# Routing of a mixture-of-experts layer moved into the preceding sequence stage, by groups of chunks and a table of slots in HBM

### Which function is being tuned?

```python
# u: (2, 2048, 256); 4096 tokens in all
zxbcdt = u @ in_proj_w                       # z 512, xBC 768, dt 8
xBC = silu(conv4(xBC) + conv_bias); dt = softplus(dt + dt_bias)
y = ssd(x * dt, -exp(A_log) * dt, B, C) + D_param * x
y = rmsnorm(y * silu(z)) * norm_weight
x1 = layernorm(u + y @ out_proj_w)
probs = softmax(x1 @ Wr)                     # 8 experts
e, p = argmax(probs), max(probs)             # for each token; the first of equals
h = gelu(x1 @ W1[e] + b1[e])                 # 256 -> 1024
out = layernorm(x1 + p * (h @ W2[e] + b2[e]))
```

### What was edited?

The chunks are put into groups (six of 4, three of 2, two of 1), and each group is routed inside the middle stage: nine VectorE operations for a group and one more for each of its chunks choose the expert, keep running counts, and give each token a row in a table `slots` in HBM, in which each expert has a range of its own; they are called between the large operations of the step. ScalarE takes the exponentials, the normalisation of x1 (from VectorE) and the scaled mean square (from GpSimd). TensorE has two small products for a group. GpSimd works out the reciprocal deviations once for a group and scatters each chunk's (token number, probability) pairs to the table. The routing stage is gone: SyncE loads the first rows of each expert's range, which are the lists of the first 8 blocks, one for each expert; VectorE works out a table for the other 31 blocks after it has fetched the weights of the first two, and GpSimd gathers their lists block by block. The residual rows have a ring of 6 buffers in place of 2, expert loads are issued by SyncE, and those of the last three experts wait until the first rows are gathered. Router weights are centred beforehand in place of a correction of the logits.

```diff
 ROWS = 6
+RING = 6
+CAP = T
+SLOTS = NE * CAP
 KD, KF, KI = D // P, FF // P, DI // P
 DTR = NH + NE
 DTW = 32
...
+GROUPS = [(lo, 4) for lo in range(0, NC - 8, 4)] + [(lo, 2) for lo in range(NC - 8, NC - 2, 2)] + [(NC - 2, 1), (NC - 1, 1)]
+GMAX = 4
+PICK, PLACE = 5, 4
+
...
+def scatter_steps():
+    steps, in_step = {}, {}
+    for lo, n in GROUPS:
+        for c in range(lo, lo + n):
+            t = lo + n + 5 + (lo + n + 5 <= NC)
+            while in_step.get(t, 0) == (1 if t < NC - 2 else 2):
+                t += 1
+            in_step[t] = in_step.get(t, 0) + 1
+            steps[c] = t
+    return steps
+
...
+
+def due(t, after):
+
+    return [g for g, (lo, n) in enumerate(GROUPS) if lo + n + after == t]
...
+        def expert_ready(eng, c):
+
+            if c == 0:
+                eng.wait_ge(s_early, EARLY)
+            if c in s_late:
+                eng.wait_ge(s_late[c], 32 if c > 5 else 16)
+
...
+                    wait(sp, s_x1st[c % RING], 16 * (c // RING))
+                    sp.dma_start(u_res[:, c % RING, :], u[c % NB, (c // NB) * P:(c // NB + 1) * P, :]
+                                 ).then_inc(s_ures[c % RING], 16)
+                if t == 0:
+                    sp.wait_ge(s_pre_t, PAIRS)
...
+                for c in at_step(x1_steps(), t):
 
                     wait(sp, q_x1, c + 1)
-                    sp.dma_start(x1_rows[rows(c):rows(c) + P, :], u_res[p]).then_inc(s_x1st[p], 16)
-                c, p = t - 3, 1 - par
-                if on(c):
-
-                    wait(sp, s_x1st[p], 16 * (c // 2))
-                    sp.dma_start(u_res[p], u[p, (c // NB) * P:(c // NB + 1) * P, :]).then_inc(s_ures[p], 16)
+                    lo = (c // NB) * P + (c % NB) * L
+                    sp.dma_start(x1_rows[lo:lo + P, :], u_res[:, c % RING, :]).then_inc(s_x1st[c % RING], 16)
 
             mamba_steps(step)
 
 
...
+            mamba_done(sp)
+            sp.dma_start(entries[:, 0:STATIC, :], slots.rearrange("(e s) x -> s e x", e=NE)[0:P, :, :]).then_inc(g_static, 16)
+            sp.wait_ge(g_x[AHEAD - 1], 16)
+            sp.wait_ge(q_y, NC)
+            sp.wait_ge(q_yv, 4 * NC)
+            expert_dma(sp, s_late[5], 5, (1,))
+            expert_dma(sp, s_late[6], 6)
+            expert_dma(sp, s_late[7], 7)
+
+            for q in range(4):
...
 
-                    wait(pool, q_sq, c + 1)
+                    wait(pool, q_msq, c + 1)
                     wait(pool, q_r, 4 * (c - 2) + 2)
-                    pool.tensor_scalar(rms[:, p:p + 1], ssq[:, p:p + 1], 1.0 / DI, EPS, ALU.mult, ALU.add
-                                       ).then_inc(q_rms, 1)
-                    wait(pool, q_rms, 2 * c + 1)
-                    pool.tensor_tensor(rms[:, p:p + 1], rms[:, p:p + 1], half_neg[:, 0:1], ALU.pow).then_inc(q_rms, 1)
-                c = t - 4
-                if on(c):
-
-                    wait(pool, q_r, 4 * c + 4)
-                    pool.tensor_scalar(rstd[:, c:c + 1], mv[:, c, 1:2], EPS, None, ALU.add).then_inc(q_rstd, 1)
-                    wait(pool, q_rstd, 2 * c + 1)
-                    pool.tensor_tensor(rstd[:, c:c + 1], rstd[:, c:c + 1], half_neg[:, 0:1], ALU.pow
+                    pool.tensor_tensor(rms[:, p:p + 1], msq[:, p:p + 1], half_neg[:, 0:1], ALU.pow).then_inc(q_rms, 1)
+                for g in due(t, 3):
+                    lo, n = GROUPS[g]
+                    cs = slice(lo, lo + n)
+
+                    wait(pool, q_r, 4 * (lo + n))
+                    pool.tensor_scalar(rstd[:, cs], mv[:, cs, 1], EPS, None, ALU.add).then_inc(q_rstd, 1)
+                    wait(pool, q_rstd, 4 * g + 1)
+                    pool.tensor_tensor(rstd[:, cs], rstd[:, cs], half_neg[:, 0:1].broadcast_to([P, n]), ALU.pow
                                        ).then_inc(q_rstd, 1)
+                    wait(pool, q_rstd, 4 * g + 2)
+                    pool.tensor_tensor(shift[:, cs], mv[:, cs, 0], rstd[:, cs], ALU.mult).then_inc(q_rstd, 1)
+                    wait(pool, q_rstd, 4 * g + 3)
+                    pool.tensor_scalar(shift[:, cs], shift[:, cs], -1.0, None, ALU.mult).then_inc(q_rstd, 1)
+                for c in at_step(scatter_steps(), t):
+
+                    if c == 0:
+                        pool.wait_ge(s_vacant, 16)
+                    wait(pool, r_place, PLACE * (group_of(c) + 1))
+                    pool.indirect_dma_start(slots, bass.IndirectOffsetOnAxis(ap=slot_i[:, c:c + 1], axis=0),
+                                            pairs[:, c, :], None, bounds_check=SLOTS - 1, oob_is_err=False
+                                            ).then_inc(s_slots, 16)
 
...
-                    pool.tensor_tensor(oh_blk[:, v, cs, :], blk_eq[:, cs, :],
-                                       value[:, cs].unsqueeze(2).broadcast_to([P, GT, COLS]), ALU.mult
-                                       ).then_inc(s_ohb, 1)
-
...
+                pool.wait_ge(s_x1st[r], 16 * len(range(r, NC, RING)))
...
             def bstep(i):
+                c = i + AHEAD + 1
+                if STATIC <= c < BLOCKS:
+
+                    wait(pool, s_route, 1)
+                    pool.indirect_dma_start(entries[:, c, :], None, slots,
+                                            bass.IndirectOffsetOnAxis(ap=idx_i[:, c - STATIC:c - STATIC + 1], axis=0),
+                                            bounds_check=SLOTS - 1, oob_is_err=False).then_inc(g_entry[c % 2], 16)
                 c = i + AHEAD
                 if 0 <= c < BLOCKS:
...
+                def rank_products():
+                    for g in due(t, 5):
+                        n = GROUPS[g][1]
+
+                        wait(pe, r_pick, picks(g + 1))
+                        wait(pe, q_be, min(t, NC))
+                        wait(pe, q_cbm, min(t, NC))
+                        wait(pe, r_place, PLACE * (g - 1) + 1)
+                        ranks = bank[7][:, 0:n * NE]
+                        pe.matmul(ranks, masks[:, M_LT, :], flat(onehot[g % 2][:, 0:n, :]), start=True, stop=False)
+                        pe.matmul(ranks, ones, flat(before[g % 3][:, 0:n, :]), start=False, stop=True).then_inc(r_rank, 1)
+
                 if t > 0:
                     channels(t, par)
...
                     wait(pe, q_be, c)
                     wait(pe, q_cbm, c)
+                    for g in due(t, 6):
+                        wait(pe, r_place, PLACE * g + 1)
...
                               start=True, stop=True).then_inc(q_st, 1)
+                rank_products()
 
             mamba_steps(step)
 
 
-            pe.wait_ge(s_rv, ROUTE_ONEHOT)
...
+                for c in at_step(x1_steps(), t):
+
+                    wait(act, q_rstd, 4 * (group_of(c) + 1))
+                    act.activation(u_res[:, c % RING, :], u_res[:, c % RING, :], ACT.Identity, bias=shift[:, c:c + 1],
+                                   scale=rstd[:, c:c + 1]).then_inc(q_x1, 1)
                 c, p = t - 1, 1 - par
...
+                for g in due(t, 5):
+                    lo, n = GROUPS[g]
+
+                    wait(act, r_pick, picks(g) + 2)
+                    wait(act, r_place, PLACE * g)
+                    for j in range(n):
+                        act.activation(ex[:, j, :], lt[:, j, :], ACT.Exp, scale=rstd[:, lo + j:lo + j + 1],
+                                       accum_out=total[:, j:j + 1]).then_inc(r_exp, 1)
                 c, p = t - 1, 1 - par
...
+                    wait(act, q_sq, c + 1)
+                    wait(act, q_rms, c - 1)
+                    act.activation(msq[:, p:p + 1], ssq[:, p:p + 1], ACT.Identity, bias=eps_col, scale=1.0 / DI
+                                   ).then_inc(q_msq, 1)
 
...
+                def pick_max():
+                    for g in due(t, 4):
+                        lo, n = GROUPS[g]
+                        wait(dve, q_r, 4 * (lo + n - 1) + 1)
+                        dve.tensor_reduce(top[:, 0:n], logits[:, lo:lo + n, :], AX, ALU.max).then_inc(r_pick, 1)
+
+                def pick_gap():
+                    for g in due(t, 4):
+                        lo, n = GROUPS[g]
+                        wait(dve, r_pick, picks(g) + 1)
+                        wait(dve, r_exp, lo)
+                        dve.tensor_tensor(lt[:, 0:n, :], logits[:, lo:lo + n, :], top[:, 0:n].unsqueeze(2)
+                                          .broadcast_to([P, n, NE]), ALU.subtract).then_inc(r_pick, 1)
+
+                def pick_first():
+                    for g in due(t, 4):
+                        n = GROUPS[g][1]
+                        wait(dve, r_pick, picks(g) + 2)
+                        dve.scalar_tensor_tensor(out=first[:, 0:n, :], in0=lt[:, 0:n, :], scalar=0.0,
+                                                 in1=prio.unsqueeze(1).broadcast_to([P, n, NE]), op0=ALU.is_equal,
+                                                 op1=ALU.mult).then_inc(r_pick, 1)
+
+                def pick_lowest():
+                    for g in due(t, 4):
+                        n = GROUPS[g][1]
```

(210 more changed lines are left out.)

275 lines of the change are left out of this document (100 added, 175 removed).

### What did one profiled run look like?

One profiled execution on the slowest core, in us unless ns is written; L12 is line 12 of the kernel. 1 busy time (PEld: TensorE's weight loads), 2 busy tenths in 40 slices (PEclk: granted clock), 3 DMA queues, 4 the chain that ended last, 5 costly groups with the idle time before them and its releaser, 6 DMA issues. The chain is left out here.

```text
span 766.7 us, 14768 instructions
## 1 busy us (share of the span) xinstructions
PE 692.2 (90%) x4946; PEld 568.3 (74%) x4946; DVE 531.9 (69%) x1429; ACT 416.7 (54%) x964; POOL 431.2 (56%) x472
## 2 busy tenths in 40 slices
PE   6778999999999999999998136999999999999993
PEld 4665777777777777777765035999999999999992
DVE  1769999999999999999996593444444444444442
ACT  2477877877877877877873002333333333343330
POOL 0046787788788788788784053354454454444422
PEclk9899999999999999999999556999999999999997
DMA  8275000000004000020004601011111111101100
GB/s 273 78 261 179 8 22 30 21 22 28 22 23 138 21 22 28 23 76 30 22 22 142 244 0 42 28 36 34 39 35 33 41 33 38 42 28 36 37 2 0
DMA packets 30667, 42.96 MB, mean 56 GB/s; under 512 B 4637, under 2 KB 25761, under 8 KB 30466
## 3 DMA queue, kind: packets, MB, share of 16 engines
q1 hardware_dynamic: 16354, 15.92, 6.5%
q10 hardware_dynamic: 10496, 16.78, 6.4%
q0 software_dynamic: 3744, 9.31, 4.0%
HBM read 33.61 MB, written 9.31 MB: 56 GB/s over the span
## 5 line engine op out<-in xcount | busy, mean ns | idle before, releaser
L978 DVE SCALAR_TENSOR_TENSOR arena<-bank,arena 128x128 f32<-128x128 f32 x576 | 154.5, 343 | 12.2 <-ACT arena L790 10.6
L725 PE MATMUL bank<-arena 128*128 128x128 f32 x1248 | 147.2, 276 | 0.3 <-issue 0.3
L725 PEld LDWEIGHTS bank<-arena 128*128 128x128 f32 x1248 | 143.9, 193 | 0.7 <-issue 0.6
L737 PE MATMUL bank<-arena 128*128 x624 | 141.0, 379 | 0.0
L423 POOL TENSOR_TENSOR one_pass<-arena 128x1024 fp32r<-128x1024 f32 x64 | 119.9, 1893 | 37.1 <-ACT arena L775 37.1
L903 ACT ACTIVATE arena<-bank,arena 128x128 f32<-128x128 f32 x312 | 89.2, 369 | 84.0 <-PE bank L725 84.0
L737 PEld LDWEIGHTS bank<-arena 128*128 128x128 f32 x624 | 115.6, 190 | 14.1
L538 PEld LDWEIGHTS bank<-arena 128*128 128x128 f32 x768 | 94.5, 195 | 18.4 <-issue 14.9
L538 PE MATMUL bank<-arena 128*128 128x131 f32 x768 | 95.5, 281 | 3.2 <-DVE arena L978 3.2
L1181 DVE TENSOR_TENSOR arena<-bank,arena 128x256 f32<-128x256 f32 x39 | 16.6, 425 | 117.2 <-PE bank L737 117.2
L484 POOL TENSOR_SCALAR arena<-arena 128x1 f32<-128x1 f32 x39 | 8.9, 229 | 137.6 <-DVE arena L1190 137.6
(11 more groups left out here) (170 smaller groups left out, 1171.7 us busy)
## 6 DMA issues: line engine op xcount, KB each, us to landing
arena<-in_L_ffn_W ACTq DMA_DIRECT2D x16, 1024.0 KB, 7.6
arena<-in_L_attn_u SPq DMA_DIRECT2D x16, 256.0 KB, 5.5
arena<-in_L_attn_u SPq DMA_DIRECT2D x32, 128.0 KB, 2.1
x_rows<-arena SPq DMA_DIRECT2D x32, 128.0 KB, 1.7
arena<-in_L_attn_in_proj_w SPq DMA_DIRECT2D x1, 1280.0 KB, 9.6
arena<-in_L_ffn_b SPq DMA_DIRECT2D x1, 1024.0 KB, 4.9
arena<-x_rows,arena POOLq DMA_INDIRECT x39, 3.3
out<-arena POOLq DMA_INDIRECT x39, 2.5
```

The source lines that it names most:

```text
L725: mm = pe.matmul(bank[(1, 6)[p] + m // 4][:, (m % 4) * P:(m % 4 + 1) * P], w1_cur[p][:, k, m * P:(m + 1) * P], xgT[p][:, k, :], start=(k = ...
L737: mm = pe.matmul(bank[3 + p][:, 0:D], hT[p][:, k, :], w2_sb[:, bass.ds(e, 1), k, :] .rearrange("p o d -> p (o d)"), start=(k == 0), stop=( ...
L978: dve.scalar_tensor_tensor(out=cv[p][:, m, :], in0=conv_in(m, k, P), scalar=cw_sb[:, m, k:k + 1], in1=cv[p][:, m, :], op0=ALU.mult, op1=AL ...
```

### What were the times without the change?

| what | value |
|---|---|
| median of 3 runs | 767.94 us (767.47 to 768.97) |
| the profiled execution, its own time | 768.53 us |
| its span | 766.7 us |
| busy share PE, DVE, ACT, POOL | 90%, 69%, 54%, 56% |
| share of the chain that ended last: PE | 39% |
| PE bank L725, PE bank L737 in that chain (the two expert products) | 18%, 18% |
| gather of rows `arena<-x_rows,arena` x39 | 1.47 us on POOL, 3.3 us to landing |
| scatter `out<-arena` x39 | 1.04 us on POOL, 2.5 us to landing |

### Faster or slower?

Run time went up by 1.6%.

The changed kernel takes 780.81 us (median of 4 runs, 779.71 to 783.55) beside 768.46 us before: slower, by a ratio of 1.016 with an interval of 1.014 to 1.018. That is clear of the noise, though under 2%. The forecast was 746 us. The span of the profiled execution is 777.9 us beside 766.7 us.

The account below looks back on a forecast made before the run. The prediction took VectorE and TensorE to set the middle stage's pace and TensorE the blocks'. From 767.9 us it took 28 us won between the stages and added 6 us in the middle stage: 746 us, range 735 to 758 us.

Parts of the forecast that it names:

- The price of the small operations in the middle stage: Middle stage: thirteen small VectorE operations per four chunks at some 173 ns each; with waits 0.2 us a chunk, 6 us in all.
- ScalarE as the slow engine: Middle stage: ScalarE's added work delays copies and exponentials for VectorE, 1 us a chunk, 32 us, 772 us; chance of slower 0.06.
- The shorter way between the stages: Between middle stage and blocks: six buffers and late weights held back let block 0 begin near 440 us, 28 us won.
- The last residual step: End of middle stage: no waits for a store and a load, so some 8.5 us earlier, near 420 us.
- From the last residual step to block 0: Between the stages: one chunk's routing, its scatter, the list load and first gather remain, 20 us in place of 40.0.
- the work of one chunk: After the last residual step: statistics, reciprocal deviation, choice and rank of one chunk, 5 us.
- The scatter of the last pairs: Between the stages, after the last chunk's choice and rank: its scatter, 4 us.
- the load of the eight lists: Between the stages, after the last scatter: loading the eight lists, 4.5 us.
- the first gather with its issue: Between the stages, just ahead of block 0: the first gather including issue, 6.5 us.
- The prediction's step of 11.2 us: Middle stage of the kernel before: a step of one chunk takes about 11.2 us.

### Why was the prediction wrong?

**The price of the small operations in the middle stage failed.** The prediction priced thirteen small VectorE operations for four chunks at 173 ns each, the duration of a small operation of the kernel before, added ScalarE's load, and gave 0.2 us a chunk and 6 us in all. Waits of these operations on GpSimd were not in it. The 29 steps measured became 31.4 us longer, and the kernel 12.4 us slower in place of 22 us faster. The main cause is that the routing operations with two SBUF inputs wait for GpSimd: the operation that marks each token's expert, 32 columns wide, took 5.7 us in three of its six 32-column executions, 1.0 us in two and 3.2 us in the mean, while GpSimd ran its multiplications over SBUF back to back; the 5.7 us ended 0.05 to 0.06 us after the last of these did. With that operation's second input in PSUM, at the same place, it took 0.18 us and the kernel 767.3 us in place of 780.8. With the choice behind it reading its second input from PSUM as well, and moved ahead of the taps, the kernel took 762.2 us, and with the running counts moved to where GpSimd is at its last large operation or past it 755.4 us. Those three edits leave all the routing work in the middle stage and take 25.8 of the 31.4 us away. No run took GpSimd's work away instead; that the wait is for GpSimd rests on where it ends and on these three edits.

The 5.6 us that remain are near the 6 us of the prediction, but that does not confirm its price of 0.2 us a chunk, as a wait of this kind is still in them. VectorE's addition of the D term to y, 512 columns with both inputs in SBUF, in the kernel before and in the last of the three, from 100 to 350 us:

```profile
L1039 DVE TENSOR_TENSOR arena<-arena 128x512 f32<-128x512 f32 x22 | 15.0, 680 | 0.0
L1231 DVE TENSOR_TENSOR arena<-arena 128x512 f32<-128x512 f32 x22 | 21.8, 990 | 0.0
```

Where it takes over 1 us, from 130 to 330 us, it ends some 0.55 us after a large GpSimd operation has ended. The 0.31 us more for each chunk are 9 us of VectorE's time over 29 steps; how much of that reaches the length of the steps was not tried.

The row of 173 ns was no measure for this. It is a bn_aggr, which has one input; the large operations that run beside GpSimd's long multiplications in the kernel before, the taps of the convolution, read one input from PSUM. The Trainium skill, on the page "SBUF — State Buffer" in the section "Who interferes with whom", says that "A DVE instruction with two SBUF inputs contends with a GpSimd instruction that reads SBUF", and that one with at most one SBUF input, outside its two-port modes, does not. The trace agrees on both sides: 5.71 us for the marking that began 0.09 us into a GpSimd multiplication, 0.18 us for the same operation with one input in PSUM that began 0.09 us into the same multiplication, and 0.17 to 0.18 us for a reduction of the same 32 columns in SBUF beside GpSimd's longest ones. The Trainium skill, on the page "SBUF — State Buffer" in the section "SBUF: two separate sides", has the loser blocked for the other's whole instruction. In this trace the wait ended behind one GpSimd instruction (1.00 us) or went on over four (5.71 us), and the measurement decides.

**A wait of VectorE cost more than its own length.** The two steps around a 5.71 us wait became 4.2 us and 3.4 us longer. TensorE, which waits for what VectorE does behind it, stood idle for 5.71 us, and its granted clock fell to 0.50, that is 1.2 GHz. Its work behind the pause:

```profile
185.72 2.05 PE L800 MATMUL bank<-arena 128*128 128x512 f32 x2 [5.71 <-issue]
187.56 3.72 PE L639 MATMUL bank<-arena 128*128 128x131 f32 x24
```

The pair of products took 2.05 us where it takes 1.06 to 1.10 us in the kernel before, and the 24 channel products 3.72 us where they take 2.84 us. These 1.8 to 1.9 us are a good half of the 3.4 us. The rest is VectorE's delay handed on: the pair began 0.87 us after the step's silu on ScalarE, and 0.68 us ahead of it in the same step of the kernel before.

**ScalarE as the slow engine was the wrong rival.** The strongest way to be slower was put at ScalarE's added work delaying the copies and exponentials that VectorE needs, with 1 us a chunk and 772 us. The amount was about right (31.4 us over 29 steps) and the cause wrong: in the 100 us from 100 to 200 us ScalarE is busy for 80.2 us in the changed kernel and 81.2 us before. In the kernel with those three edits it is busy for 87.8 us, with all of its added work, and a step is 0.2 us longer than before in the mean.

**The shorter way between the stages was right in kind, 28 us forecast and 20.6 us measured.** Two terms were off.

- The last residual step (the sum of u and the output product of chunk 31, on VectorE) was to come 8.5 us earlier, since it no longer waits for a store and a load. Counted from the silu of chunk 31 it comes 27.8 us later where it was 31.1 us, so 3.3 us earlier. The load no longer holds it, but waits between GpSimd and ScalarE do. In the timeline of the changed kernel:

```profile
448.95 0.24 POOL L538 TENSOR_SCALAR arena<-arena 128x2 f32<-128x2 f32 x1
449.23 1.09 ACT L935 ACTIVATE arena<-arena 128x256 f32<-128x256 f32 x2 [3.37 <-POOL arena L538]
450.23 0.62 ACT L968 ACTIVATE arena<-arena 128x512 f32<-128x512 f32 x1
451.17 0.57 ACT L977 COPY arena<-bank 128x512 f32<-128x512 f32 x1
451.79 3.56 PE L707 MATMUL bank<-arena 128*128 128x264 f32 x8 [3.02 <-ACT arena L977]
453.97 0.24 POOL L538 TENSOR_SCALAR arena<-arena 128x1 f32<-128x1 f32 x1
454.24 0.60 ACT L935 ACTIVATE arena<-arena 128x256 f32<-128x256 f32 x1 [2.51 <-POOL arena L538]
454.75 0.29 ACT L954 ACTIVATE arena<-arena 128x8 f32<-128x8 f32 x1
455.51 0.17 DVE L1090 TENSOR_TENSOR arena<-arena 128x8 f32<-128x8 f32 x1 [4.41 <-ACT arena L954]
456.54 0.47 DVE L1206 SCALAR_TENSOR_TENSOR arena<-bank,arena 128x256 f32<-128x256 f32 x1
```

  ScalarE, in its order, normalises x1 of the group of chunks 28 and 29 (L935) before it squares and copies y of chunk 31 (L968, L977), and so waits for the four small GpSimd operations on the group's deviation; the last output product (L707) waits for that copy and ends at 455.35 us. A second wait of the same kind ends last: ScalarE stands before x1 of chunk 30 until GpSimd has its deviation (454.21 us), only then takes the exponentials of the group before (L954), and VectorE, idle for 4.41 us, has the choice for chunk 30 (from L1090 on) to do ahead of the residual step (L1206).
- From the last residual step to block 0 the prediction had 20 us, and 22.7 us were measured. From the residual step to the end of the scatters' issue it took 7.2 us where 5 were put for the work of one chunk, as GpSimd issues three scatters there one behind the other. The scatter of the last pairs was put at 4 us and took 6.43 us until its landing, after its issue; the load of the eight lists took 3.92 us (4.5 forecast), and the first gather with its issue 5.1 us (6.5 forecast).

**Where the gain went.** The 20.6 us won between the stages were paid for with 31.4 us in the middle stage; with -0.2 us ahead of them and +0.6 us in the blocks this is the 11.2 us by which the profiled span grew. What stays open is the choice between VectorE and GpSimd at the end of a GpSimd operation: two marking operations that began 0.09 and 0.10 us into the same GpSimd operation took 5.71 and 1.00 us, and no row tells them apart. How the last 5.6 us divide between VectorE's work, what is left of the waits and ScalarE's work wasn't tried. The prediction's step of 11.2 us was 11.5 us in the kernel before (333.9 us over 29 steps); no term of its sum rests on it.

### What carries over to other kernels?

Before a small VectorE operation is put between large ones, look at what GpSimd does at that moment: with two SBUF inputs it may cost as much as GpSimd's whole run of operations, whatever its own size. Read one input from PSUM, where VectorE has a bank for itself at that moment, or move the operation to where GpSimd stands idle, and look again afterwards, since the wait can move on to the next operation with two SBUF inputs (here to the choice, 2.6 us, and then to the first count, 1.6 us). A small operation whose mean is far above that of its neighbours on the same columns is the sign of this in a profile, while the busy share of the engine hides it (96.6 of 100 us here).

### What did the hardware show that was not expected?

- A wait on GpSimd's SBUF work stands in the profile as duration of the VectorE instruction, not as idle time with a releaser: 5.71 us for 32 columns, with 0.0 us of idle time shown ahead of it.
- The wait can span several GpSimd instructions that follow each other: 5.71 us over one of 1.05, two of 1.88 and one of 1.04 us.
- With two SBUF inputs the same operation took 0.45 us where it began 0.64 us into a GpSimd multiplication of 1.04 us, in a copy of the kernel before with this operation added in six steps, and 1.00 or 5.71 us where it began 0.09 to 0.11 us into one, in the changed kernel. The copy took 770.8 us, and 769.5 us with the input in PSUM, with overlapping intervals: there the operation was all but harmless.
